# A graph layer's first edge loop: a node chunk moved from group 117 to 108, the last mixing product placed inside the chunks, the last twenty tiles contracted in two pieces

## What was changed

The third chunk starts at group 108 (the first two at 80 and 92). The first two pieces of the mixing's last product stay at groups 77 and 79; the other six run in pairs at groups 83, 95 and 111, three groups into a chunk. Contraction is described by a list of parts, and the last five groups become two parts, of two and three groups. The adds of a contraction run eight at a time over three groups instead of four at a time over five; the last part's twelve run at once, behind one load of addresses. The move to the next window pass is issued five groups before the loop's end on VectorE instead of after it.

```diff
--- before.py
+++ after.py
@@ -43,10 +43,14 @@
 NW = N + WIN
 H = 64
 KH = 32
-GR = 5
+GR = 12
 QT = ET // 4
 QB = 5
 NB = QT // QB
+PARTS = [(QB * b, QB) for b in range(NB - 1)] + [(QT - QB, 2), (QT - QB + 2, 3)]
+NC = len(PARTS)
+CONAT = [g + 7 for g, _ in PARTS[:-2]] + [QT - 1, QT + 2]
+ADDAT = [g + 10 for g, _ in PARTS[:-3]] + [QT - 1, QT + 2, QT + 3]
 XT_ = QT + 2
 CH = H + 1 + KH
 MIX0 = 4
@@ -54,10 +58,10 @@
 MPER = 3
 AAT = MIX0 + MPER * NT + 5
 H1AT = [AAT + 4 + 2 * i for i in range(8)]
-MOAT = [H1AT[-1] + 2 + 2 * i for i in range(8)]
 QN = 512
 CQ = NT // 4 - 1
-CHAT = [2 * MOAT[-1] + 4 + 24 * c for c in range(CQ)]
+CHAT = [2 * (H1AT[-1] + 5), 2 * (H1AT[-1] + 17), 2 * (H1AT[-1] + 33)]
+MOAT = [H1AT[-1] + 2, H1AT[-1] + 4] + [a // 2 + 3 for a in CHAT for _ in range(2)]
 DONE = [(c + 1) * QN * ET // N + 16 for c in range(CQ)]
 ETP = 512
 ROUND = 24
@@ -538,7 +542,7 @@
                 if n >= 2:
                     b, k = divmod(n - 2, QB)
                     if k == 0:
-                        act.wait_ge(S["s_con"], j * NB + max(b - 2, -1) + 2)
+                        act.wait_ge(S["s_con"], j * NC + max(b - 2, -1) + 2)
                     ins = act.activation(AFT[0:CH, b % 2, 32 * k:32 * k + 32].rearrange("p (t w) -> p t w", t=4),
                                          ps[0:CH, 4, P:2 * P].rearrange("p (t w) -> p t w", t=4)[:, :, 0:WIN], ACT.Copy)
                 ins.then_inc(S["s_ae"], 1)
@@ -548,16 +552,18 @@
                 b, k = divmod(n, QB)
                 act.wait_ge(S["s_seg"], j * QT + n + 2)
                 if k == 0:
-                    act.wait_ge(S["s_con"], j * NB + max(b - 2, -1) + 2)
+                    act.wait_ge(S["s_con"], j * NC + max(b - 2, -1) + 2)
                 act.activation(OU[:, b % 2, :, 32 * k:32 * k + 32].rearrange("p q (t w) -> p q t w", t=4),
                                ps[:, 2 + n % 2, :].rearrange("p (t q w) -> p q t w", t=4, q=16),
                                ACT.Copy).then_inc(S["s_oc"], 1)
 
             def contracted(j, b):
 
-                act.wait_ge(S["s_con"], j * NB + b + 2)
-                act.wait_ge(S["s_rmw"], (j * NB + max(b - 2, -1) + 1) * 20 + 1)
-                act.activation(UB[:, b % 2, :], ps[:, 5, 0:160], ACT.Copy).then_inc(S["s_conc"], 1)
+                g, w = PARTS[b]
+                cs = slice(32 * (g % QB), 32 * (g % QB + w))
+                act.wait_ge(S["s_con"], j * NC + b + 2)
+                act.wait_ge(S["s_rmw"], j * ET + max(g // QB - 1, 0) * 20 + 1)
+                act.activation(UB[:, g // QB % 2, cs], ps[:, 5, cs], ACT.Copy).then_inc(S["s_conc"], 1)
 
             def mix(j, n):
 
@@ -628,9 +634,9 @@
                     if 0 <= n + 2 < QT:
                         edges(j, n + 2)
                     chunks(j, 2 * n + 1)
-                    b, k = divmod(n - 9, QB)
-                    if 0 <= b < NB and k == 0:
-                        contracted(j, b)
+                    for b in range(NC):
+                        if n == CONAT[b] + (2 if b < NC - 3 else 1 if b == NC - 3 else 0):
+                            contracted(j, b)
                     if 0 <= n < QT:
                         outer(j, n)
                 act.wait_ge(S["s_xnd"], (j + 1) * (16 * CQ))
@@ -875,14 +881,17 @@
 
             def contract(j, b, part):
 
+                g, w = PARTS[b]
+                h, cs = g // QB % 2, slice(32 * (g % QB), 32 * (g % QB + w))
                 if part == 0:
-                    pe.wait_ge(S["s_oc"], j * QT + b * QB + QB + 1)
-                    pe.wait_ge(S["s_ae"], j * XT_ + b * QB + QB + 3)
-                    pe.wait_ge(S["s_conc"], j * NB + b + 1)
-                    pe.matmul(ps[0:H, 5, 0:160], wV[0:CH, :], AFT[0:CH, b % 2, :], start=True, stop=False)
+                    pe.wait_ge(S["s_oc"], j * QT + g + w + 1)
+                    pe.wait_ge(S["s_ae"], j * XT_ + g + w + 3)
+                    pe.wait_ge(S["s_conc"], j * NC + b + 1)
+                    pe.matmul(ps[0:H, 5, cs], wV[0:CH, :], AFT[0:CH, h, cs], start=True, stop=False,
+                              skip_group_check=True)
                 for q in range(16)[(0, 6, 12)[part]:(6, 12, 16)[part]]:
-                    mm = pe.matmul(ps[q % 2 * H:(q % 2 + 1) * H, 5, 0:160], W2S[:, q, :], OU[:, b % 2, q, :],
-                                   start=(q == 1), stop=(q >= 14))
+                    mm = pe.matmul(ps[q % 2 * H:(q % 2 + 1) * H, 5, cs], W2S[:, q, :], OU[:, h, q, cs],
+                                   start=(q == 1), stop=(q >= 14), skip_group_check=True)
                 if part == 2:
                     mm.then_inc(S["s_con"], 1)
 
@@ -936,13 +945,13 @@
                         mm = pe.matmul(ps[:, 6 + i % 2, :], GM[:, g, o * P:(o + 1) * P], YT[:, g, 512 * c:512 * c + 512],
                                        start=(g == 0), stop=(g == 1))
                     mm.then_inc(S["s_h1"], 1)
-                if n in MOAT:
-                    i = MOAT.index(n)
+                for i in [i for i in range(8) if MOAT[i] == n]:
                     c, o = divmod(i, 2)
                     if i < 2:
                         pe.wait_ge(S["s_h1e"], j * 8 + 8)
                     else:
                         pe.wait_ge(S["s_moe"], j * 8 + i - 1)
+                        pe.wait_ge(S["s_rowe"], (j * CQ + c - 1) * 4 + 2)
                     for g in range(2):
                         mm = pe.matmul(ps[:, 6 + i % 2, :], w2m[:, g, o * P:(o + 1) * P], H1T[:, g, 512 * c:512 * c + 512],
                                        start=(g == 0), stop=(g == 1))
@@ -1004,8 +1013,10 @@
 
                 for c in range(CQ):
                     if h == CHAT[c]:
-                        pe.wait_ge(S["s_rmw"], (j * NB) * 20 + DONE[c] + 1)
-                        pe.wait_ge(S["s_moe"], (j + 1) * 8)
+                        pe.wait_ge(S["s_rmw"], j * ET + DONE[c] + 1)
+                        pe.wait_ge(S["s_moe"], j * 8 + 2 * c + 2)
+                    elif h == CHAT[c] + 9:
+                        pe.wait_ge(S["s_moe"], j * 8 + 2 * c + 4)
                     chunk(j * CQ + c, c, h - CHAT[c])
 
             with pe.Fori(0, npass) as j:
@@ -1016,17 +1027,25 @@
                     chunks(j, 2 * n)
                     if n + 3 < QT:
                         edge_net(j, n + 3)
+                    if n == QT - 1:
+                        for k in range(3):
+                            contract(j, NC - 2, k)
                     if 0 <= n < QT + 2:
                         affine(j, n, 1)
-                    b, k = divmod(n - 7, QB)
-                    if 0 <= b < NB and k < 3:
-                        contract(j, b, k)
+                    for b in range(NC - 2):
+                        if 0 <= n - CONAT[b] < (3 if b < NC - 3 else 2):
+                            contract(j, b, n - CONAT[b])
+                    if n == CONAT[NC - 3] + 1:
+                        contract(j, NC - 3, 2)
+                    if n == QT + 2:
+                        for k in range(3):
+                            contract(j, NC - 1, k)
                     if 0 <= n + 2 < QT:
                         edge_rows(j, n + 2)
                     chunks(j, 2 * n + 1)
                     if 0 <= n < QT:
                         outer(j, n)
-                pe.wait_ge(S["s_conc"], (j + 1) * NB + 1)
+                pe.wait_ge(S["s_conc"], (j + 1) * NC + 1)
                 pe.wait_ge(S["s_upr"], (j + 1) * (2 * CQ))
 
             pe.wait_ge(S["s_base"], 1)
@@ -1421,13 +1440,25 @@
                                       SW[:, b % 2, 4 * k:4 * k + 4, 0:WIN].unsqueeze(2).broadcast_to([P, 4, KH, WIN]),
                                       ALU.mult).then_inc(S["s_mask"], 1)
 
-                def add(b, k, first):
-
-                    if k == 0:
-                        dve.wait_ge(S["s_conc"], j * NB + b + 2)
-                    v = vacc[:, bass.ds(first[k % 4], WIN)]
-                    dve.wait_ge(S["s_rmw"], (j * NB + b) * 20 + k + 1)
+                def add(m, start):
+
+                    b, k = divmod(m, 4 * QB)
+                    v = vacc[:, bass.ds(start, WIN)]
+                    dve.wait_ge(S["s_rmw"], j * ET + m + 1)
                     dve.tensor_tensor(v, v, UB[:, b % 2, WIN * k:WIN * k + WIN], ALU.add).then_inc(S["s_rmw"], 1)
+
+                def adds(b, step):
+
+                    g, w = PARTS[b]
+                    a = 4 * (g + 2 * step)
+                    n = min(8, 4 * (g + w) - a)
+                    if b == NC - 1:
+                        n = 4 * w
+                    first = window_starts(a, n)
+                    if step == 0:
+                        dve.wait_ge(S["s_conc"], j * NC + b + 2)
+                    for i in range(n):
+                        add(a + i, first[i])
 
                 def mix(n):
 
@@ -1484,14 +1514,14 @@
                             select((n + 1) // QB)
                         masks(n + 1)
                     chunks(2 * n)
-                    b, k = divmod(n - 10, QB)
```

(11 more changed lines are left out.)

## The computation

```python
xn = _layernorm(x)
x = x + L0_gnn(xn, edge_attr_128, ...) + L0_mix(xn)
x = x + L0_ffn(_layernorm(x))
...
# in L0_gnn
msg  = relu(bn(relu(bn(x))[node_in] @ w1 + b1))
kern = (relu(edge_input @ kw1 + kb1) @ kw2 + kb2).reshape(-1, H + 1, H)
msg  = einsum('ejk,ek->ej', kern[:, 1:, :], msg) + kern[:, 0, :]
update = segment_sum(msg * edge_weight[:, None], node_out, num_segments=N)
out  = bn(relu(bn(update)) @ w2 + b2)
# in L0_mix, ret being the attention's output plus its input
h = gelu(ret @ w1 + b1)
return h @ w2 + b2 + x
```

## Where the time went without the edit

| | before |
|---|---|
| time, median of 3 | 1563.85 us (1560.24 to 1563.96) |
| profiled execution | 1556.43 us |
| span of the profile | 1554.6 us |
| TensorE busy (matmul) | 1277.3 us, 82% |
| VectorE busy | 943.1 us, 61% |
| GpSimd busy | 956.2 us, 62% |
| ScalarE busy | 570.9 us, 37% |

### Profiler output for the unedited kernel

The page is one execution under the profiler, slowest core; times in us unless marked ns, Lnnn a source line. Parts: engine busy times, 40 slices in busy tenths (PEclk is TensorE's granted clock), DMA queues, the critical chain, the costliest instruction groups (busy, mean ns, idle before and its releaser), DMA issues.

```text
span 1554.6 us, 39735 instructions
## 1 busy us (share of the span) xinstructions
PE 1277.3 (82%) x13342; PEld 747.6 (48%) x13342; DVE 943.1 (61%) x2528; ACT 570.9 (37%) x1857; POOL 956.2 (62%) x1004
## 2 busy tenths in 40 slices
PE   3578788878888787875688898899888888986999
PEld 2245455555454465553344444444444444433567
DVE  5545555644344555544467776776777676758783
ACT  3233333333332333421343454445445432233520
POOL 0677777777777777730677777777777777730000
PEclk9698988989899999986699999999999999997999
DMA  7332323333233333314333333433333333420001
GB/s 229 101 88 69 86 70 87 75 82 81 75 88 76 88 76 102 102 41 183 107 107 111 108 114 114 114 112 113 112 111 111 113 113 113 113 88 1 1 17 36
DMA packets 80155, 144.87 MB, mean 93 GB/s; under 512 B 25530, under 2 KB 34266, under 8 KB 79448
## 3 DMA queue, kind: packets, MB, share of 16 engines
q0 software_dynamic: 40000, 81.98, 20.0%
q1 hardware_dynamic: 39960, 60.38, 13.0%
HBM read 136.04 MB, written 6.24 MB: 92 GB/s over the span
## 4 chain that ended last, share of the span: by engine, by line
PE 45%; POOL 16%; issue 15%; DVE 11%; DMA 7%; ACT 4%; DVEq 2%; SPq 0%; POOLq 0%; ACTq 0%; PEldq 0%
POOL ring L455 13%; PE ps L1087 6%; PE ps L1073 5%; PE ps L1060 5%; DMA ring<-mtab,src 5%; PE ps L871 4%; DVE arena L1551 4%; PE ps L1242 4%; PE ps L1233 4%; POOL arena L466 3%; PE ps L884 3%; PE ps L1109 3%; DVE arena L1549 2%; PE ps L1096 1%; ACT wfT L656 1%
## 5 line engine op out<-in xcount | busy, mean ns | idle before, releaser
L466 POOL DMA_INDIRECT arena<-utab,src x500 | 475.2, 950 | 227.0 <-issue 142.7
L455 POOL DMA_INDIRECT ring<-mtab,src x500 | 480.7, 961 | 196.5 <-issue 186.2
L1419 DVE TENSOR_TENSOR arena<-ps,ring 128x1024 f32<-128x1024 f32 x125 | 153.1, 1225 | 257.3 <-PE ps L871 246.0
L1551 DVE TENSOR_TENSOR arena<-ps,arena 128x768 f32<-128x768 f32 x250 | 226.5, 947 | 0.0
L644 ACT ACTIVATE arena<-ps 128x512 f32<-128x512 f32 x195 | 117.5, 603 | 271.9 <-PE ps L1060 265.0
L1073 PE MATMUL ps<-arena 64*128 64x256 f32 x1008 | 149.2, 416 | 72.5 <-DVE arena L1551 71.9
L1087 PE MATMUL ps<-arena 128*8 128x128 f32 (+1 forms) x4000 | 171.5, 315 | 0.0
L1073 PEld LDWEIGHTS ps<-arena 64*128 64x128 f32 x1008 | 90.2, 191 | 143.6 <-issue 103.9
L871 PE MATMUL ps<-arena,ring 128*64 128x128 f32 x2000 | 155.7, 304 | 0.0
L1060 PE MATMUL ps<-arena 64*64 64x256 f32 (+1 forms) x1560 | 139.4, 429 | 11.6 <-DMA arena<-in_rbf 6.8
L1087 PEld LDWEIGHTS ps<-arena 128*8 128x8 f32 x4000 | 99.9, 93 | 87.1 <-issue 61.2
(11 more groups left out here) (249 smaller groups left out, 1792.2 us busy)
## 6 DMA issues: line engine op xcount, KB each, us to landing
arena<-in_eaT SPq DMA_DIRECT2D x125, 256.0 KB
ring<-mtab,src POOLq DMA_INDIRECT x500
arena<-utab,src POOLq DMA_INDIRECT x500
arena<-in_rbf SPq DMA_DIRECT2D x132, 32.0 KB
utab<-arena SPq DMA_DIRECT2D x4, 512.0 KB
ring<-in_fw SPq DMA_DIRECT2D x2, 1024.0 KB, 6.6
XT<-in_xT SPq DMA_DIRECT2D x2, 1000.0 KB
out<-XT SPq DMA_DIRECT2D x15, 128.0 KB, 1.7
```

The lines of the kernel that those rows point to most:

```text
L455: pool.indirect_dma_start(MR[:, n % 4, k, 0:H], None, mtab, bass.IndirectOffsetOnAxis(ap=src[:, 4 * n + k:4 * n + k + 1], axis=0)).then_in ...
L466: pool.indirect_dma_start(G1[:, n % NSLOT, k, :], None, utab, bass.IndirectOffsetOnAxis(ap=src[:, 4 * n + k:4 * n + k + 1], axis=0)).then_ ...
L1419: dve.tensor_tensor(RM[:, n % 2, :, :, :], ps[:, 1, 0:P].rearrange("p (t q) -> p t q", t=4).unsqueeze(3).broadcast_to([P, 4, KH, WIN]), SW ...
L1551: return dve.tensor_tensor(q[:, :, 3 * part - 2:3 * part + 1, :], tp[:, :, part + 1:part + 2, :].broadcast_to([P, 4, 3, H]), x[:, :, 1:4, ...
```

## Timing with the edit

The edit saved 0.97% of the run time.

| | before | after |
|---|---|---|
| time, median of 4 | 1562.05 us (1560.04 to 1563.96) | 1544.44 us (1542.05 to 1546.66) |
| ratio after / before | | 0.9903, 95% interval 0.9883 to 0.9923 |
| span of the profile | 1554.6 us | 1540.3 us |
| last gather of the first loop ends | 677.73 us | 677.30 us |
| last outer products end | 682.89 us | 680.14 us |

The kernel is faster by 1.0% (0.8 to 1.2%), some 12 to 18 us; the medians of the table lie 17.6 us apart. The traces place 12 us of it: the final chunk starts 12.97 us earlier. The final chunk itself then takes 0.79 us longer (38.12 us to the second loop's first gather, 37.33 us before), so that the second loop starts 12.2 us earlier.

The account below looks back on a forecast made before the run. GpSimd's gathers were taken to bound the first edge loop, with the path at its end. Outer products at 682.9 us plus 1.5, 2.5, 1.3 and 3.2 us start the final chunk near 691.4; 1563.85 - 13.5 gives about 1550 us, range 1544 to 1556.

Parts of the forecast that it names:

- The gathers bound the loop, and moved TensorE work is absorbed.: First edge loop: GpSimd issues a gather every 1.25 us; TensorE's 92.7 us of waits for rows should absorb the moved work.
- The rival: First edge loop: paired mixing products unabsorbed (10.3 us), row-copy waits, gather stalls and late contractions cost 22 us, about 1572 us; slower 0.04.
- The last outer products can't come sooner than 682.9 us, since the gathers set them.: End of the first edge loop: the last outer products were to end at 682.9 us, unchanged, as the gathers set them.
- Closing transposes and copies, estimated at 1.5 us.: Behind the last outer products: two closing transposes and copies were to take an estimated 1.5 us.
- The contraction of three groups, at most 2.5 us.: Loop's end, after the closing transposes: the contraction of three groups was to take at most 2.5 us, as for five.
- Copy and handovers, 1.3 us.: Between last contraction and final chunk: 1.3 us, from 9.23 us of idle TensorE less five times 1.58 us of adds.
- Twelve adds behind one load, 3.2 us, straight after the copy.: Last adds before the final chunk: twelve behind one load of addresses, at 0.265 us each, 3.2 us.
- final chunk forecast for 691.4 us: Behind the first edge loop: the final chunk was to start near 691.4 us, some 13.5 us earlier, shifting everything behind it.

## Review

### Why the prediction was right, and where its terms were off

The main cause of the gain is that the third chunk's last steps no longer stand ahead of the last contraction in TensorE's order. The last contraction ends at 683.34 us instead of 695.68, and the final chunk, which waits for every add, starts at 691.94 instead of 704.91. Counted from the end of the last gather, the final chunk starts after 14.6 us instead of 27.2, 12.5 us sooner. Of these, 6.5 us came with the chunks and mixing products alone moved (the kernel took 0.9934 of the time before), and 10.8 us went when the third chunk and its pair of mixing products alone were put back, to groups 117 and 120 (0.9977), where the adds by eight also held up the chunk's layer norm. The whole change takes 0.9903.

Point by point:

- *The gathers bound the loop, and moved TensorE work is absorbed.* This held. GpSimd waited for TensorE 7.3 us in all and never over 0.3 us, and the last gather ended at 677.30 us, 0.43 us earlier than before. The three pairs of mixing products took 3.65 to 3.70 us each, and TensorE waited at most 0.23 us for row copies in front of one. The rival, that pairs and copies would hold up the gathers, did not come about.
- *The last outer products can't come sooner than 682.9 us, since the gathers set them.* This was wrong: they ended at 680.14 us, 2.75 us sooner. TensorE began on the last group's rows at 678.75 us, 1.45 us after the last gather's end; before the change it was the third chunk that kept it until 680.95. The Trainium skill, "Perfetto Trace Analysis", section "DMA Instruction — SWDGE (GPSIMD)", says that the end the profiler gives for such an instruction is when the descriptors are written, not when the data has arrived. The trace agrees, with these 1.45 us and the wait on the gathered rows in front of the first weight load; but how far the rows really lag could only be read where TensorE was waiting for them.
- *Closing transposes and copies, estimated at 1.5 us.* From 680.14 to the contraction's first matmul at 681.64 us: 1.5 us.
- *The contraction of three groups, at most 2.5 us.* It took 1.7 us, to 683.34.
- *Copy and handovers, 1.3 us.* This was too much: 0.3 us from the contraction's end to the copy's, and 0.3 us from the last add to the final chunk. The 1.3 us, taken from the kernel before, held the move to the next window pass, which stood between its last add, ended at 704.12 us, and the final chunk (first row below this list). The change itself moves this step ahead, to 661.65 us; the last handover fell from 0.79 to 0.28 us.
- *Twelve adds behind one load, 3.2 us, straight after the copy.* This was the largest miss. The copy ended at 683.64 us, the twelve adds began at 687.93, 4.3 us later, and ended at 691.66. In between VectorE loaded the addresses of the eight adds of the first small piece (the first two of the last five groups) and did those adds, and then loaded twelve addresses (a gap of 1.3 us). The prediction took the earlier adds for done and the loads for hidden. The adds themselves took 3.7 us: 0.265 us each was a quarter of 1.06 us for four, but they start 0.30 us apart. VectorE's queue is what sets the end now: with the eight adds left out the final chunk started 2.8 us sooner behind the last gather, though the last contraction did not.

In the chain of waits of the kernel before, the move to the next window pass is L1349, on VectorE, and the final chunk's start L957:

```profile
704.05 0.41 DVE base L1349
...
704.91 1.84 PE ps L957 x2
```

The misses have opposite signs: 2.75 us at the outer products, 0.8 at the contraction and 0.7 at the handovers the one way, 4.3 us of VectorE's earlier adds and loads and 0.5 at the last adds the other. That they nearly cancel is luck, and it is why a final chunk forecast for 691.4 us started at 691.94. The mechanism, the third chunk out of the way of the last contraction at no cost to the gathers, is what held. The measured 1544.44 us lies 5.6 us under the forecast of 1550 and 0.4 us inside the range; the traces place 12 us of the gain, where 13.5 was forecast, and the rest is of the size by which series of one kernel differ: against the 1557.81 us that the kernel before took beside the experiments, 1544.44 is 13.4 us less.

The parts of the change need each other. With the third chunk at the loop's end, the rest of the change brought 1.7 us in the trace, since the last contraction still waited for the chunk. With the chunk gone from there, the adds by eight, the chunk at 108 instead of 110 and the earlier move to the next window pass brought 2.0 us between two traces. Of these, 0.5 us is that move and 0.6 us the adds (forty of them with their loads take 15.2 us by eight, 15.8 by four); the other 0.8 us is a copy that came later in the trace of the kernel without these three, where TensorE ran at a granted clock of 0.52 instead of 1.00, and is not shown to be their work. The two pieces of the last contraction brought 4.1 us more, as the contraction before the last is then finished a group sooner and VectorE's forty adds begin 4.0 us earlier; whether the split of the last five groups adds anything to that was not tried.

### What to carry to other kernels

Work that is to hide behind a bound loop must end before the loop does: what was left of it in the tail here stood, in TensorE's order, ahead of the work that the end waited for, though the loop itself had room for it. When a tail is shortened, follow the queue of every engine in it back to its last idle moment, not only the last instruction's own inputs; here the next bound was a backlog of forty small adds. And where rows are waited for in the trace, read from there when they arrive; an engine that comes late for another reason hides it, as TensorE did in the kernel before.

### What the runs showed of the hardware

Loading the addresses of the next adds into VectorE's registers is not hidden while VectorE works through a backlog: the idle time before the adds is 0.53 us for four addresses, 0.83 to 0.94 us for eight and 1.30 to 1.49 us for twelve; the load itself (L1357 in the chain) takes 0.20, 0.45 and 0.70 us. The adds, each waiting for the one before, start 0.30 us apart. So twenty adds took 7.4 to 7.8 us by four and 7.0 to 7.3 us by eight.

The final chunk became 0.79 us longer, 0.67 us of it in the feed-forward product, here in the timelines of the kernel before and then after:

```profile
720.33 5.38 PE L986 MATMUL ps<-arena,wfT 128*128 128x512 f32 x8 [0.69 <-ACT arena L609]
```

```profile
707.36 6.05 PE L995 MATMUL ps<-arena,wfT 128*128 128x512 f32 x8 [0.69 <-ACT arena L615]
```

In both, weight loads of this product take 0.34 us at first and 0.19 us later, as TensorE's granted clock goes from 0.51 and 0.53 (the lower of its two levels, 1.2 GHz) to 1.00 (the higher, 2.4 GHz); before, that came 3.5 us after the product's start (723.83), and after the change 5.0 us (712.39). TensorE was busy without a gap up to that point in both. The mean granted clock over the whole final chunk was 0.64 before and 0.63 after. What moved the point was not tried.
